# Sixteen constant matmuls ahead of the first pack, and three packs of weights asked for later

## The chip, the cores and the metric

The kernel runs on the 8 cores of one Trainium2 chip. Every core runs the same program on its own data, and no core talks to another. The metric is the device time in microseconds (us) of the slowest of the eight cores. Within a core five engines work side by side: PE (TensorE, matrix multiplies; PEld is its load of weights), DVE (VectorE), ACT (ScalarE), POOL (GpSimd) and SP (SyncE, which here only asks for DMA transfers).

## The reference

A decoder of two layers on x of shape (4, 256, 128), with a context ctx of (4, 64, 128). Six blocks follow each other, each with a residual sum and a layernorm:

```python
x = ln(x + L0_attn(x))          # 16 heads of 8; scores + sigmoid(et_gate)*time_bias + is_gate; softmax
x = ln(x + L0_xattn(x, ctx))    # 16 heads against 64 context rows, with an additive bias
x = ln(x + L0_ffn(x))           # 8 experts, top 2, gelu
x = ln(x + L1_attn(x))          # differential attention: softmax(A1) - lambda * softmax(A2)
x = ln(x + L1_xattn(x, ctx))    # keys and values from the context and from x
x = ln(x + L1_ffn(x))           # 8 experts, top 2, silu, and a shared expert
```

In the first attention the rows of V are taken through a reshape, so that a core's 16 "heads" s are 4 true heads of each of the 4 batches. Everything is in float32.

## The kernel before

**Staging.** All inputs of a core lie in six packs in HBM, one tensor each, 128 partitions wide: `first` (586 KB: x transposed, the first attention's three projections, its biases, gates, the head masks), `second` (320 KB: identity and the window of the time bias), `third` (1025 KB: x for the residual, output projections, all of the second block), `fourth` (2056 KB: the first expert block), `fifth` (1057 KB: differential and second cross attention, routers), `sixth` (3456 KB: the last block's experts). The sync engine's queue asks for the six one behind the other (L481) with no wait between them, each with a semaphore `arrived[p]`; then it asks for 16 small transfers that rearrange a weight of the fifth pack into `d1_w` (L486), and at the end it stores the result.

**The order of work.** A hand-written list `ORDER` names the steps; each engine's block walks it and does its own part of each step, so each engine's instructions are in a fixed order, and the engines meet through semaphores. PSUM has eight banks with `full` and `free` semaphores (class `Banks`).

**The start.** Step `a0_project`: PE waits for `first`, makes q (8 instructions, since each float32 matmul is two) and k for all batches; DVE writes `q_neg` (L1111), ACT `k_all` (L872). DVE makes the first three masked heads (L1145, `QB`), then in `a0_bias` waits for `second` and builds `bias_neg` (L1122). POOL makes the other thirteen masked heads (L1032), but ahead of them in its program stand a row of memsets, a wait for `third`, and five instructions on it (L1013 to L1019).

**The first attention.** Head by head: `scores` on PE (four instructions of 256 columns, 3 banks in turn), `exps` on DVE (L1154, two halves: add bias, find the least) and ACT (L879, two halves: exponential and sum, which raises `exp_new` once a head), `finish` on DVE (L1170, L1172: times the reciprocal, raises `probs_new`), `turn` on PE (L556, four transposes) with the copy out on ACT, and once in four heads `values`. PE's order begins: scores 0, 1, 2, 3, turn 0, scores 4, turn 1, `a0_values` (16 small instructions on the first pack), scores 5, turn 2. DVE's begins: `a0_project`, three masks, `a0_bias`, exps 0, exps 1, finish 0, exps 2, finish 1, exps 3, finish 2, `a0_values` (L1136), exps 4. Scores 3 is the first to need a mask of POOL's.

**Later.** L909 loads ACT's tables: `table Gelu` in the first expert block, `table Exp` ahead of the differential attention, `table Silu` in the last block. `stay_busy` puts matmuls of the identity with itself ahead of some waits of PE (table `BUSY`), with no use for their result.

Of the kernel before, what the change touches and what calls it, by code (L numbers as in the profile page):

```python
# [31 lines left out]
P = 128  # L32
B, T, D = 4, 256, 128
TC = 64
H, HD = 16, 8
# [35 lines left out]
}  # L71
PACK_COLS = {p: sum(w for _, w in parts) for p, parts in PACKS.items()}

def attention(kind, items, mask_ahead):
# [204 lines left out]
SCORES, TURNS, OUTS, REST = (0, 1, 2), (3, 4), (5,), (6, 7)  # L281
# [14 lines left out]
D1_ALONE = 1  # L296


def decoder(nc, I, out):
    with ExitStack() as ctx:  # L300
        def sb(name, shape, dt=F32):
            return ctx.enter_context(nc.sbuf_tensor(name, shape, dt))

        def sem(name):
            return ctx.enter_context(nc.semaphore(name))

        banks = Banks(ctx, nc)
        PS = ctx.enter_context(nc.psum_tensor("PS", [P, 8, 512], F32))
# [98 lines left out]
        x1_spare = sb("x1_spare", [P, 2, X1K], BF16)  # L407
        spare = sb("spare", [P, 1])
        neghalf = sb("neghalf", [P, 1])

        arrived = {p: sem("arrived_" + p) for p in PACKS}
        v_chain = sem("v_chain")
        p_chain = sem("p_chain")
        zeroed = sem("zeroed")
        padded = sem("padded")
        gate_exp = sem("gate_exp")
        masked = sem("masked")
        least_new = sem("least_new")
        exp_new = sem("exp_new")
# [58 lines left out]
        @block.sync  # L478
        def _(sp):
            for p in PACKS:  # L480
                sp.dma_start(packs[p][:, :], I[p]).then_inc(arrived[p], 16)  # L481

            at = sum(w for name, w in PACKS["fifth"][:3])
            for g in range(G4):
                for i in range(G4):
                    sp.dma_start(d1_w[HD * (G4 * g + i):HD * (G4 * g + i + 1), :],  # L486
                                 I["fifth"][STRIP * i:STRIP * i + HD, at + g * D:at + (g + 1) * D]).then_inc(d1_w_in, 16)

            sp.wait_ge(x_new, X_NEW[("f1", 0)])
            sp.dma_start(out, X[:, 0, :]).then_inc(stored, 16)  # L490
            sp.wait_ge(stored, 16)
# [3 lines left out]
        def _(pe):  # L495
            def mm(o, l, r, start=True, stop=True):
                return pe.matmul(o, l, r, start=start, stop=stop, skip_group_check=True)  # L497
# [12 lines left out]
                pe.transpose(PS[:, i, 0:P], src, ident).then_inc(banks.full[i], 1)  # L510

            def a0_project():
                pe.wait_ge(arrived["first"], N_IN)
                for key, w in (("a0_q", V["a0_wq"]), ("a0_k", V["a0_wk"])):
                    i = banks.take(pe, key, REST)
                    for b in range(B):
                        last = mm(PS[STRIP * b:STRIP * (b + 1), i, 0:T], w, xT[:, b, :])
                    last.then_inc(banks.full[i], 1)
# [320 lines left out]
            def f1_down(e):  # L839
                banks.await_read(pe, ("f1_h", e))  # L840
                i = banks.take(pe, ("f1_y", e), YS)
                for t in range(HH):
                    last = mm(PS[:, i, 0:D], hid[:, e % HIDS, t * P:(t + 1) * P], wd[:, e, t, :], t == 0, t == HH - 1)
                last.then_inc(banks.full[i], 1)

            part = {"a0_project": a0_project, "a0_values": a0_values, "scores": scores, "turn": turn, "values": values,
                    "a0_out": a0_out, "x0_context": x0_context, "x0_turn": x0_turn, "x0_query": x0_query,
                    "x0_scores": x0_scores, "x0_probs": x0_probs, "x0_values": x0_values, "x0_back": x0_back, "x0_out": x0_out,
# [242 lines left out]
        def _(dve):  # L1091
            nlink = [0]

            def link(ins):

                nlink[0] += 1
                ins.then_inc(v_chain, 1)
                dve.wait_ge(v_chain, nlink[0])
# [7 lines left out]
                return ap.rearrange("p (h d) -> p h d", d=HD)  # L1106

            def a0_project():
                dve.wait_ge(arrived["first"], N_IN)
                i = banks.await_full(dve, "a0_q")  # L1110
                link(dve.tensor_scalar(q_neg[:, 0, :], PS[:, i, 0:T], V["a0_bq"], -SCALE, ALU.add, ALU.mult))  # L1111
                dve.sem_inc(banks.free[i], 1)
# [327 lines left out]
            def f1_weigh(e):  # L1440
                i = banks.await_full(dve, ("f1_y", e))
                weigh(PS[:, i, 0:D], 0, e, e == E).then_inc(banks.free[i], 1)
                banks.await_read(dve, ("f1_y", e))

            part = {"a0_project": a0_project, "a0_bias": a0_bias, "a0_values": a0_values, "mask": mask_, "exps": exps,
                    "finish": finish, "turn": turn, "add": add, "var": var, "normed": normed,
                    "var_both": var_both, "normed_both": normed_both,
# [110 lines left out]
```

## Time and profile before

| | us |
|---|---|
| median of 3 runs | 209.99 (209.92 to 210.25) |
| the profiled execution | 209.28 |
| span of its slowest core (core 2) | 207.2 |
| spans of its eight cores | 198.9 to 207.2 |

Busy shares of the span on core 2: PE 85%, DVE 57%, ACT 41%, POOL 22%. The DMA engines are busy in the first 32 us and nearly idle afterwards. The profiled execution's time is 2.1 us above its slowest core's span; that is what lies around the span. Times in the rows count from the span's start of the core they are of. The engines' busy shares say little here, since the stages have different limits. What is to be read is when each stage begins on each core, and which wait ends last ahead of it.

### The profile page before, as it was taken

The page shows a single profiled execution, that of the slowest core. Times are in us where ns is not written, and L with a number is a line of the kernel's source. Part 1 is how long each engine was busy: PE and PEld are TensorE (multiplying, and loading weights), DVE is VectorE, ACT ScalarE, POOL GpSimd, SP SyncE. Part 2 cuts the span into 40 slices and gives each one's busy share as a digit, 9 for nine tenths or more (in the row PEclk, how much of TensorE's full clock was granted, in tenths as well). Part 3 has the DMA queues.
Part 4 walks back from the last instruction along what each step waited for, and adds up shares of the span by engine and source line. Part 5 has one row for each costly group of instructions (what it writes and reads, how often), then busy time and mean ns, then how long its engine had stood idle before and what let it go on. Part 6 is the DMA issues. An engine that isn't in the chain of part 4 may idle for free.

```text
span 207.2 us, 4194 instructions; the slowest of 8 cores (198.9 to 207.2 us)
## 1 busy us (share of the span) xinstructions
PE 175.9 (85%) x1540; PEld 125.3 (60%) x1540; DVE 119.1 (57%) x407; ACT 85.0 (41%) x207; POOL 45.0 (22%) x67
## 2 busy tenths in 40 slices
PE   0859989969799898988998998899599988769991
PEld 0538867756589896976434332243198566558891
DVE  0673998863783675554645767721145866544744
ACT  2064678780338622404002573635301555423320
POOL 8176293100201011785700000000013000011001
PEclk9987999999999999999655999999969999999998
DMA  7999970000000000000000000000000000000000
GB/s 191 264 311 332 358 240 6 0 3 3 0 0 5 0 0 3 0 3 2 0 0 0 3 2 0 3 0 0 2 3 0 0 0 3 2 3 0 0 0 13
DMA packets 1283, 9.09 MB, mean 44 GB/s; under 512 B 240, under 2 KB 496, under 8 KB 752
## 3 DMA queue, kind: packets, MB, share of 16 engines
q1 hardware_dynamic: 1264, 8.84, 13.6%
q8 instruction: 12, 0.20, 0.4%
q14 instruction: 7, 0.06, 0.1%
HBM read 8.77 MB, written 0.07 MB: 43 GB/s over the span
## 4 chain that ended last, share of the span: by engine, by line
PE 51%; issue 15%; DVE 14%; ACT 7%; POOL 6%; DMA 5%; SPq 0%; POOLq 0%; DVEq 0%; ACTq 0%
PE PS L497 43%; DMA of_third<-in_third 5%; PE PS L556 3%; POOL QB L1041 2%; ACT PR L879 2%; PE PS L552 2%; POOL QB L1046 1%; ACT PT L863 1%; DVE PR L1154 1%; PE PS L736 1%; DVE QB L1293 1%; DVE d_top L1191 1%; DVE acc L1344 1%; PE PS L510 1%; DVE x_mx L1296 1%
## 5 line engine op out<-in xcount | busy, mean ns | idle before, releaser
L497 PEld LDWEIGHTS PS<-of_second 128*128 128x128 f32 x178 | 23.7, 205 | 11.6 <-issue 7.0
L497 PE MATMUL PS<-of_second 128*128 128x128 f32 x178 | 27.5, 298 | 3.0 <-DVEq L1212 1.1
L1191 DVE TENSOR_REDUCE d_top<-PS 128x2 f32<-128x512 f32 x32 | 20.6, 687 | 14.0 <-PE PS L497 13.9
L497 PE MATMUL PS<-QB,d_qs 32*128 32x512 f32 x64 | 25.4, 773 | 1.9 <-issue 1.5
L1052 POOL TENSOR_TENSOR rstd<-ve,neghalf 128x1 f32<-128x1 f32 x9 | 5.0, 555 | 82.3 <-DVE ve L1235 82.3
L497 PE MATMUL PS<-QB,d_k 32*128 32x512 f32 x64 | 22.4, 683 | 0.0
L497 PE MATMUL PS<-k_all,QB 128*128 128x256 f32 x64 | 19.5, 442 | 2.9 <-POOL QB L1032 2.3
L879 ACT ACTIVATE PR<-PR,least 128x256 f32<-128x256 f32 x32 | 16.0, 501 | 10.4 <-DVE least L1154 10.2
L943 ACT ACTIVATE PR<-PS 128x512 f32<-128x512 f32 x16 | 8.8, 596 | 22.2 <-PE PS L497 22.2
L497 PEld LDWEIGHTS PS<-k_all,QB 128*128 128x128 f32 x64 | 13.2, 225 | 6.2 <-POOL QB L1032 2.7
L863 ACT COPY PT<-PS 128x512 f32<-128x512 f32 (+1 forms) x24 | 13.0, 540 | 4.8 <-PE PS L556 3.1
L497 PEld LDWEIGHTS PS<-QB,d_qs 32*128 32x128 f32 x64 | 8.6, 222 | 10.4 <-issue 6.7
L1154 DVE CUSTOM_DVE_ANT_0 PR<-PS,bias_neg 128x256 f32<-128x256 f32 x32 | 12.0, 417 | 3.1 <-PE PS L497 3.1
L1172 DVE TENSOR_SCALAR PR<-PR,recip 128x256 f32<-128x256 f32 x32 | 13.1, 451 | 0.6
L1056 POOL TENSOR_TENSOR rstd<-ve,neghalf 128x2 f32<-128x2 f32 x2 | 1.4, 710 | 53.3 <-DVE ve L1251 53.3
L556 PE MATMUL PS<-of_second,PR 128*128 128x128 f32 x64 | 10.2, 285 | 2.2 <-issue 1.2
L1032 POOL TENSOR_SCALAR QB<-q_neg,of_first 128x256 f32<-128x256 f32 x13 | 11.9, 934 | 0.0
L943 ACT ACTIVATE PT<-PS 128x512 f32<-128x512 f32 x16 | 8.7, 595 | 7.7 <-PE PS L497 7.7
L497 PE MATMUL PS<-x_keys,QB 128*128 128x319 f32 x32 | 11.4, 449 | 0.3 <-DVE QB L1145 0.2
L889 ACT ACTIVATE PR<-PS,least 128x319 f32<-128x319 f32 x16 | 8.5, 532 | 6.0 <-DVE least L1162 5.9
L556 PEld LDWEIGHTS PS<-of_second,PR 128*128 128x128 f32 x64 | 7.8, 146 | 4.9 <-issue 4.0
L1041 POOL TENSOR_SCALAR QB<-d_k,d_only 128x128 f32<-128x128 f32 x14 | 8.2, 608 | 5.4 <-DVEq L1368 5.4
(206 smaller groups left out, 319.0 us busy)
## 6 DMA issues: line engine op xcount, KB each, us to landing
of_sixth<-in_sixth SPq DMA_DIRECT2D x1, 3456.0 KB, 28.2
of_fourth<-in_fourth SPq DMA_DIRECT2D x1, 2056.0 KB, 16.1
of_fifth<-in_fifth SPq DMA_DIRECT2D x1, 1057.0 KB, 18.9
of_third<-in_third SPq DMA_DIRECT2D x1, 1025.0 KB, 9.8
of_first<-in_first SPq DMA_DIRECT2D x1, 586.0 KB, 4.0
of_second<-in_second SPq DMA_DIRECT2D x1, 320.0 KB, 5.2
d_w<-in_fifth SPq DMA_DIRECT2D x16, 4.0 KB
out<-X SPq DMA_DIRECT2D x1, 64.0 KB, 1.6
```

What stands on the lines that cost most here:

```text
L497: return pe.matmul(o, l, r, start=start, stop=stop, skip_group_check=True)
L556: last = pe.transpose(PS[:, i, kt * T + qt * P:kt * T + (qt + 1) * P], probs(kind, s, qt)[:, kt * P:(kt + 1) * P], ident)
L863: act.copy(dst, src(i)).then_inc(banks.free[i], 1)
L879: last = act.activation(probs(kind, s, qt), probs(kind, s, qt), ACT.Exp, scale=-1.0, bias=least[:, s, qt, 0:1], accum_out=sums[:, s, qt, 0:1])
L889: act.activation(PR[:, s % RING, 0:X1K], PS[:, i, 0:X1K], ACT.Exp, scale=-1.0, bias=least[:, s, 0, 0:1]).then_inc(banks.free[i], 1)
L943: act.activation(d1_probs(g, kt, i), PS[:, k, :], ACT.Exp).then_inc(banks.free[k], 1)
L1032: pool.tensor_scalar(QB[:, s, :], q_neg[:, 0, :], mask[:, m:m + 1], None, ALU.mult).then_inc(masked_p, 1)
L1041: last = pool.tensor_scalar(d1_km[:, g, j, q * P:(q + 1) * P], d1_k[:, g, q * P:(q + 1) * P], d1_only[:, j:j + 1], None, ALU.mult)
L1052: pool.tensor_tensor(rstd[:, q:q + 1], ve[:, q:q + 1], neghalf[:, :], ALU.pow).then_inc(rstd_new, 1)
L1154: last = dve.tensor_tensor_reduce(out=probs(kind, s, qt), in0=PS[:, i, qt * T:(qt + 1) * T], in1=bias_neg[:, qt, :], scale=1.0, scalar=HIG ...
L1172: last = dve.tensor_scalar(probs(kind, s, qt), probs(kind, s, qt), recip[:, s, qt, 0:1], None, ALU.mult)
L1191: last = dve.tensor_reduce(d1_top[:, g % 2, qt, :, STRIP * i + TOP_ROW:STRIP * i + TOP_ROW + 1].rearrange("p j w -> p (j w)"), PS[:, k, :] ...
```

## The change

Two things. The sync engine waits for `exp_new`, which ACT raises once for each head of the first attention, to reach 4 before it asks for the fourth pack, 8 before the fifth, and 16 (all heads) before the sixth; the 16 transfers into `d1_w` stand behind them as before. And a tile `plain` of 128x128 ones is written by DVE as its first instruction; PE waits for it and multiplies it with itself sixteen times into the bank that the q projection takes next, ahead of its wait for the first pack. Nothing reads these results.

```diff
+LATE = {"fourth": 4, "fifth": 8, "sixth": H}
...
+EARLY = 16
...
+        plain = sb("plain", [P, P])
...
+        plain_new = sem("plain_new")
...
         @block.sync
         def _(sp):
             for p in PACKS:
+                if p in LATE:
+                    sp.wait_ge(exp_new, LATE[p])
                 sp.dma_start(packs[p][:, :], I[p]).then_inc(arrived[p], 16)
...
             def a0_project():                       (PE)
+                pe.wait_ge(plain_new, 1)
+                for _ in range(EARLY):
+                    mm(PS[:, REST[0], 0:P], plain[:, :], plain[:, :])
                 pe.wait_ge(arrived["first"], N_IN)
...
             def a0_project():                       (DVE)
+                dve.memset(plain[:, :], 1.0).then_inc(plain_new, 1)
                 dve.wait_ge(arrived["first"], N_IN)
```

## Rows read from the trace of the kernel before

**Rows 1.** Spans and granted clocks by core: the slowest and two others.
```profile
core 1: 198.9 us, clock 0.994
core 2: 207.2 us, clock 0.947
core 7: 203.6 us, clock 0.982
```
**Rows 2.** Instructions on the first pack, core 2: duration ns min/median/max, first and last start.
```profile
L909 ACT ACTIVATE spare<-of_first x3: 203/203/203, 65.1 to 191.3; 128x1 f32<-128x1 f32 x3
L1136 DVE TENSOR_TENSOR a_vals<-PS,of_first x2: 281/286/290, 20.7 to 20.9; 128x128 f32<-128x128 f32 x2
```
**Rows 3.** The same view, core 1.
```profile
L909 ACT ACTIVATE spare<-of_first x3: 203/203/203, 62.2 to 183.1; 128x1 f32<-128x1 f32 x3
L1136 DVE TENSOR_TENSOR a_vals<-PS,of_first x2: 281/286/292, 17.8 to 18.0; 128x128 f32<-128x128 f32 x2
```
**Rows 4.** The same view, core 7.
```profile
L909 ACT ACTIVATE spare<-of_first x3: 203/203/206, 65.8 to 187.8; 128x1 f32<-128x1 f32 x3
L1136 DVE TENSOR_TENSOR a_vals<-PS,of_first x2: 281/286/291, 19.7 to 19.9; 128x128 f32<-128x128 f32 x2
```
**Rows 5.** Chain that ended last, core 2: start us, us, what.
```profile
1.66 9.81 DMA of_third<-in_third
...
21.95 0.87 PE PS L497 x4
...
151.18 6.46 PE PS L497 x44
```
**Rows 6.** Timeline of PE, core 2: start us, us, what, idle before and its releaser.
```profile
4.83 1.94 PE L497 MATMUL PS<-of_first 128*32 128x256 f32 x16 [4.83 <-DMA of_first<-in_first]
7.36 4.61 PE L497 MATMUL PS<-k_all,QB 128*128 128x256 f32 x12 [0.59 <-DVE QB L1145]
...
14.31 2.07 PE L497 MATMUL PS<-k_all,QB 128*128 128x256 f32 x4 [2.34 <-POOL QB L1032]
...
18.69 1.87 PE L497 MATMUL PS<-of_first 128*128 128x32 f32 x16
```
**Rows 7.** Timeline of PE, core 1.
```profile
7.24 5.41 PE L497 MATMUL PS<-k_all,QB 128*128 128x256 f32 x12 [0.60 <-DVE QB L1145]
```
**Rows 8.** Timeline of POOL, core 2.
```profile
11.54 0.46 POOL L1013 TENSOR_TENSOR x_fb<-of_third 128x128 f32<-128x128 f32 x1 [5.79 <-DMA of_third<-in_third]
...
13.33 2.75 POOL L1032 TENSOR_SCALAR QB<-q_neg,of_first 128x256 f32<-128x256 f32 x3
```
**Rows 9.** Timeline of DVE, core 2.
```profile
6.06 0.48 DVE L1111 TENSOR_SCALAR q_neg<-PS,of_first 128x256 f32<-128x256 f32 x1 [6.06 <-PE PS L497]
...
8.24 0.55 DVE L1122 TENSOR_SCALAR bias_neg<-of_second,gates_ 128x512 f32<-128x512 f32 x1
...
9.60 0.42 DVE L1154 CUSTOM_DVE_ANT_0 PR<-PS,bias_neg 128x256 f32<-128x256 f32 x1 [0.81 <-PE PS L497]
...
13.99 0.88 DVE L1172 TENSOR_SCALAR PR<-PR,recip 128x256 f32<-128x256 f32 x2
```
**Rows 10.** Stretches of core 2: busy (x) by engine, granted clock, DMA share, GB/s.
```profile
14.60:18.00 3.40, 3.40 (x11) 2.79 (x11) 1.83 (x8) 1.14 (x4) 3.40 (x5) 0.53 0.96 295
...
99.90:113.60 13.70, 12.73 (x40) 5.44 (x41) 6.43 (x11) 1.08 (x2) 2.64 (x2) 0.51 0.00 0
```
**Rows 11.** DMA issues of core 2: KB, us from issue to landing.
```profile
of_sixth<-in_sixth SPq DMA_DIRECT2D x1, 3456.0 KB, 28.2
...
of_first<-in_first SPq DMA_DIRECT2D x1, 586.0 KB, 4.0
```
**Rows 12.** First uses of packs four and six, and the exponentials of attention one, core 2.
```profile
L497 PE MATMUL PS<-of_fourth,fT x4: 248/256/256, 66.1 to 79.0; 128*128 128x8 f32 x4
...
L497 PE MATMUL PS<-fT,of_sixth x72: 275/275/356, 189.3 to 201.0; 128*128 128x128 f32 x72
...
L879 ACT ACTIVATE PR<-PR,least x32: 492/499/512, 10.4 to 43.7; 128x256 f32<-128x256 f32 x32
```

## The prediction, made before the changed kernel was run

> **What bounds the kernel now.** I read the spans by core first. The slowest core sets the time, and it stands well above the others: 207.2 us against 203.6 and 198.9 [rows 1]. The eight cores run one program, so I asked where they part. Two instructions serve as milestones on every core: DVE's `a0_values` (L1136, early in the first attention) and ACT's table loads (L909, the first of them in the first expert block, the last in the last block). On core 1 they start at 17.8, 62.2 and 183.1 and the span ends at 198.9: stages of 44.4, 120.9 and 15.8 us [rows 1, 3]. On core 2 they start at 20.7, 65.1 and 191.3, end 207.2: 44.4, 126.2 and 15.9 [rows 1, 2]. On core 7: 19.7, 65.8, 187.8, end 203.6: 46.1, 122.0 and 15.8 [rows 1, 4]. So from L1136 to the end an undisturbed core takes 181.1 us. Core 2 takes 186.5; the 5.3 more lie in the stretch from 99.9 to 113.6 us, where its granted clock is 0.51, that is the lower level of 1.2 GHz instead of 2.4 [rows 10]. Ahead of L1136 core 2 is 2.9 us behind core 1. The change touches only what is ahead of L1136 (and transfers that land long before their use, below), so the question is: when does L1136 start, on the core that turns out slowest?
>
> **The start, read in order.** PE's first matmul starts at 4.83 us, when `first` has landed (asked for at 0.74, 4.0 us to landing) [rows 6, 11]. Scores 0 to 2 are 12 instructions of 256 columns. They take 5.41 us on core 1 and 4.61 on core 2 [rows 6, 7], 0.45 and 0.38 each; four of the same kind later take 0.87, 0.22 each [rows 5]. So PE runs at half speed here, though no clock change is recorded so early: the durations are the evidence. On core 1 the clock did not rise within the 5.41 us of unbroken scores. On core 2 it did: n instructions at 0.435 and 12-n at 0.22 in about 4.45 us give n = 8, some 3.6 us of scores.
>
> Then PE has nothing until 14.31: it waits 2.34 us for POOL's first mask [rows 6]. POOL waited for the third pack, which landed at 11.47 (1.66 + 9.81), works on it from 11.54 to 13.33, and a mask takes 0.92 (three in 2.75) [rows 5, 8]: landing to mask, 2.84. After the idle time core 2's clock is 0.53 in 14.6 to 18.0 [rows 10], and its scores 3 take 2.07 instead of some 1.0 us [rows 6]. That early fall is why core 2 is worst at L1136.
>
> **The dummies.** DVE has nothing else to do at 0.74 us; a memset of 128x128 is an estimate of 0.2 (DVE writes 256 columns with arithmetic in 0.48 [rows 9]). PE starts at about 1.1. Sixteen float32 matmuls are 32 instructions. At the upper clock 44 such take 6.46, 0.147 each [rows 5]; at the lower I take half of the 0.43 of a 256-column one, 0.215. With the clock low throughout they end at 1.1 + 32 x 0.215 = 8.0. With a rise after the 3.6 us that core 2 needed, 17 are done, and 15 x 0.147 = 2.2 remain: 6.9. With a rise just after the 5.4 us of core 1, 25 are done and 7 x 0.147 = 1.0 remain: 7.5. I take 7.5, the nearer to the middle. Call the start of the q projection A. It was 4.8 on core 2; it becomes 7.5 (6.9 to 8.0), since the dummies are **longer than the wait** that they fill. This is a cost of 2.7 us on a core whose first pack lands early.
>
> The Trainium skill ("TensorE: Matmul & The Clock Gate", Part 1) says that the throttled clock is the default state and that activity releases it. The trace agrees: halved speed at the first matmuls, full speed after some microseconds of scores.
>
> **From A to L1136, at the upper clock.** DVE is now the longer chain. q_neg started 1.23 after A (6.06 - 4.83), and 0.4 of it was half-speed PE: now A+0.8. From q_neg to the end of bias_neg 2.73 (8.24 + 0.55 - 6.06) [rows 9]: A+3.5. Scores 0 start at A+1.7 (before 2.53 [rows 6], less half of the projection's 1.7 at half speed) and end ahead of that, and the 12 instructions end at A+1.7+2.6 = A+4.3. Exps 0 on DVE is two of some 0.35 (0.42 with overlap [rows 9]): A+4.2; exps 1 to A+4.9. ACT's two exponentials of 0.5 [rows 12] end at A+5.3. Finish 0 is 0.16 and 0.88 when POOL works beside it [rows 9]: A+6.4; exps 2 to 7.1; finish 1 to 8.2. Turn 1 then takes 0.44 and `a0_values` 1.7 (1.87 with its tail [rows 6]): A+10.4. So L1136 starts at **A + 10.4 = 17.9**, 17.3 to 18.4 by the bounds of A; I take 18.0.
>
> **The third pack.** Scores 3 can start at A+4.3 = 11.8, so the mask should be there by then, that is `third` landed by 9.0; later masks cost only from the point where the chain mask, scores 3 (0.87), turn 0, scores 4, turn 1, `a0_values` (4.5 in all) ends later than 18.0: landing after 18.0 - 4.5 - 2.84 = 10.7. Bounds: unchanged, 11.5; or as if only the first three packs were moved at the mean rate. All six, 8500 KB, are in at 3.35 + 28.2 = 31.6 [rows 11]; less 1.5 us ahead of the first byte that is 283 KB/us, and the first three are 1931 KB: 6.8 + 1.5 = 8.3. I take the middle, 9.9. So the change removes the 2.34 us wait down to perhaps 0.9, and the early fall of the clock with it, since PE keeps working nearly without a hole from 1.1 us on.
>
> The Trainium skill ("DMA: Bandwidth & Descriptors", "Queues, rings and completion order") says that a queue's descriptors are consumed in ring order on each DMA engine. By that, packs four to six stand behind the third and could not hold it up, and the landing stays at 11.5. That is the second case below; no row of one kernel alone decides it.
>
> **The late packs.** Head 3's exponential ends about a quarter of the way through the stage (10.4 to 44.2 [rows 12]), near 17 to 19 us: pack four lands some 2056/283 + 2 = 9 later, by 28, and is first used at 66.1 [rows 12]: 38 us of cover. Pack six is asked for at about 44, lands by 44 + 12 + 2 = 58, and is used at 189.3 [rows 12]. Pack five lies between. The 16 small transfers follow behind the sixth and are used by the output of the differential attention, ahead of 150 us. SP has no other work until the store at the end, so nothing queues behind its waits. The memset is DVE's first instruction, ahead of a wait of 4 us: nothing. `exp_new` is only read once more. Cost of all these: 0, between 0 and 0.1. If the cover were gone, each would cost its landing's delay in full.
>
> **The sum.** For core 2, with its 186.5 us behind L1136 unchanged: 20.7 becomes 18.0, less 2.7. The profiled execution, 207.2 + 2.1 = 209.28, becomes 206.6. The median of the runs was 0.7 above the profiled execution, so **207.3**. Cores like core 1 gain nothing (17.8 to 18.0): the change pulls the eight starts together, near the best.
>
> **Rivals.**
> 1. *Forecast*, 207.3: chance 0.60. One of eight cores again meets a long fall of the clock in the differential attention. For it: nothing there is changed, and a clock change is met by other cores too (core 7's 122.0 against 120.9 [rows 3, 4]).
> 2. *The third pack comes no sooner.* L1136 at 11.5 + 2.84 + 4.5 = 18.8 on core 2, up to the 19.7 that core 7 has now [rows 4]: a gain of 1.0 to 1.9. 208.6. Chance 0.14.
> 3. *No core meets the long fall.* Then the slowest is like core 7: 18.0 + 183.9 = 201.9, with 2.1 and 0.7: 204.7. For it: where the clock falls differs from core to core, and the shifted start may miss it. Chance 0.12.
> 4. *The slowest core usually starts like core 1*, so that only its clock is lost, and what the start gives goes to others: 210.0. Against: it needs the long fall to spare every core that starts as late as cores 2 and 7 [rows 2, 4]. Chance 0.07.
> 5. *Slower: the clock is not up when the dummies end*, nor during the scores, so they only delay. Then A is 8.0 and core 1's cold 13.1 us (17.8 - 4.7) follow: L1136 at 21.1, 0.4 behind core 2 now, more if PE waits and the clock falls again: 211. It decides if scores 0 to 2 still take over 4.8 us. Against it: 6.9 us of dummies are more than either core needed [rows 6, 7]. Chance 0.07.
>
> **How the numbers follow.** The range reaches from case 3 to the outer end of case 2, 204.5 to 209.3, and leaves out cases 4 and 5, 0.14 in all, with the tails. About 0.2% (0.4 us) is what a measurement of this kernel can tell from no change. Faster by more: cases 1 and 3 and most of 2, 0.82. Within it: case 4 and a tail of 2, 0.10. Slower: case 5 and a tail of 4, 0.08.
>
> **What would show it.** On every core the dummies from about 1.1 us, 32 instructions, ending at 6.9 to 8.0; the q projection right behind, also where the first pack landed at 4.8; scores 0 to 2 in 2.6 to 2.8 us; no wait of over 1 us for POOL's first mask, `third` landed by 10.7; L1136 at 17.3 to 18.7 on all eight cores, within 1.5 us of each other, where they were 2.9 apart; then 44.4 and 120.9 on undisturbed cores; packs four to six landed by 28, 36 and 58 with no wait for them. I am wrong if L1136 moves by less than 1 us on the slowest core, if a stage behind it changes its length on undisturbed cores, or if the long fall of the clock comes or goes with the change and not by chance.

## The result, and the profile after

| | before | after |
|---|---|---|
| median | 209.95 us (207.96 to 210.25, 4 runs) | 207.23 us (206.91 to 209.04, 4 runs) |
| ratio | | 0.9857 (95% interval 0.9823 to 0.9891) |
| the profiled execution | 209.28 | 206.91 |
| span of its slowest core | 207.2 (core 2) | 205.1 (core 7) |
| a0_values of DVE starts, eight cores | 17.8 to 20.7 us | 17.5 to 18.8 us |

Forecast were 207.3 us and a start of 18.0. Beside other kernels, with more runs, the same two kernels differ by less: see e5. Ratios compare only executions near each kernel's fastest, medians take all of them (beside e1 to e4 the kernel before had one at 205.13 us, which only the ratios feel), and means of core spans leave out the few executions in which a core had a mean clock under 0.93.

The changed kernel, spans by core (one of the five without a fall of the clock ahead of 190 us, and two of the three with a long one, the slowest last), against [rows 1]:

```profile
core 0: 200.1 us, clock 0.995
...
core 3: 204.6 us, clock 0.953
...
core 7: 205.1 us, clock 0.955
```

Its milestones, the instructions on the first pack, against [rows 2 to 4]; first core 0, then core 7 (L924 is the table load that was L909, L1152 the a0_values that was L1136):

```profile
L924 ACT ACTIVATE spare<-of_first x3: 202/203/203, 63.2 to 184.2; 128x1 f32<-128x1 f32 x3
L1152 DVE TENSOR_TENSOR a_vals<-PS,of_first x2: 280/286/292, 18.8 to 19.0; 128x128 f32<-128x128 f32 x2
```
```profile
L924 ACT ACTIVATE spare<-of_first x3: 203/203/204, 63.0 to 189.3; 128x1 f32<-128x1 f32 x3
L1152 DVE TENSOR_TENSOR a_vals<-PS,of_first x2: 281/286/292, 18.7 to 18.9; 128x128 f32<-128x128 f32 x2
```

Core 0: 18.8, then 44.4, 121.0 and 15.9 us. Core 7: 18.7, 44.3, 126.3 and 15.8. So the stages behind L1152 are what they were, the slowest core is again one with the long fall of the clock, and what moved is the start: core 2 had 20.7.

The start on core 7, PE's timeline, against [rows 6, 7]:

```profile
1.05 6.09 PE L509 MATMUL PS<-plain 128*128 128x128 f32 x32 [1.05 <-DVE plain L1124]
7.07 1.07 PE L509 MATMUL PS<-of_first 128*32 128x256 f32 x16
8.99 2.83 PE L509 MATMUL PS<-k_all,QB 128*128 128x256 f32 x12 [0.85 <-DVE QB L1161]
13.97 1.13 PE L509 MATMUL PS<-k_all,QB 128*128 128x256 f32 x4 [2.15 <-POOL QB L1047]
```

The sixteen matmuls run from 1.05 to 7.1 us and the projection stands right behind. Scores 0 to 2 take 2.83 us where they took 4.61 and 5.41: the clock is up. But what they save is lost again: PE then waits **2.15 us** for POOL's first mask, nearly as long as core 2 did before. On six of the eight cores this wait is 1.3 to 2.15 us, where the prediction asked for under 1 us on every core. POOL and the third pack on the same core, against [rows 5, 8]:

```profile
11.22 0.46 POOL L1028 TENSOR_TENSOR x_fb<-of_third 128x128 f32<-128x128 f32 x1 [5.48 <-DMA of_third<-in_third]
...
12.89 3.75 POOL L1047 TENSOR_SCALAR QB<-q_neg,of_first 128x256 f32<-128x256 f32 x4
```
```profile
of_sixth<-in_sixth SPq DMA_DIRECT2D x1, 3456.0 KB, 14.1
...
of_third<-in_third SPq DMA_DIRECT2D x1, 1025.0 KB, 9.5
```

The third pack lands at 1.66 + 9.5 = 11.2 us here, and between 9.7 and 11.2 over the cores (before: 10.2 to 12.4). The late fall, in a stretch of core 7 and the same stretch of core 0, against [rows 10]:

```profile
97.90:111.60 13.70, 12.73 (x38) 5.44 (x41) 6.56 (x11) 1.09 (x2) 2.77 (x2) 0.50 0.00 1
```
```profile
97.90:111.60 13.70, 12.30 (x67) 5.42 (x66) 10.99 (x18) 4.50 (x8) 2.91 (x2) 1.00 0.01 1
```

PE is busy for 12.7 and 12.3 of 13.7 us in both, at 1.2 GHz in the one and 2.4 in the other, with 38 matmul instructions against 67.

### The profile page after: what moved, and what is told of

Same layout as the page of the kernel before. It is cut to its first block, busy times and chain, and to the rows that moved or that the text cites. A ratio compares the mean times of both kernels' runs of the same rounds, so it can differ in the third digit from the quotient of the medians.

```text
span 205.1 us, 4259 instructions; the slowest of 8 cores (199.9 to 205.1 us)
## 1 busy us (share of the span) xinstructions
PE 177.7 (87%) x1572; PEld 128.5 (63%) x1572; DVE 119.3 (58%) x408; ACT 85.0 (41%) x207; POOL 45.0 (22%) x67
## 4 chain that ended last, share of the span: by engine, by line
PE 51%; issue 15%; DVE 14%; ACT 7%; POOL 6%; DMA 5%; SPq 0%; POOLq 0%; DVEq 0%; ACTq 0%
PE PS L509 43%; DMA of_third<-in_third 5%; PE PS L571 3%; POOL QB L1056 2%; PE PS L567 2%; ACT PR L894 2%; POOL QB L1061 2%; DVE PR L1170 1%; PE PS L751 1%; DVE QB L1309 1%; ACT PT L878 1%; DVE d_top L1207 1%; DVE acc L1360 1%; PE PS L522 1%; DVE x_mx L1312 1%
## 5 line engine op out<-in xcount | busy, mean ns | idle before, releaser
L509 PEld LDWEIGHTS PS<-of_second 128*128 128x128 f32 x178 | 23.5, 204 | 11.6 <-issue 7.0
L1207 DVE TENSOR_REDUCE d_top<-PS 128x2 f32<-128x512 f32 x32 | 20.6, 687 | 14.0 <-PE PS L509 13.9
L509 PE MATMUL PS<-k_all,QB 128*128 128x256 f32 x64 | 16.4, 387 | 3.0 <-POOL QB L1047 2.1
L509 PEld LDWEIGHTS PS<-QB,d_qs 32*128 32x128 f32 x64 | 8.7, 224 | 10.4 <-issue 6.7
L509 PEld LDWEIGHTS PS<-k_all,QB 128*128 128x128 f32 x64 | 11.1, 190 | 5.1 <-POOL QB L1047 2.5
L509 PE MATMUL PS<-x_keys,QB 128*128 128x319 f32 x32 | 11.4, 449 | 0.3 <-DVE QB L1161 0.3
## 6 DMA issues: line engine op xcount, KB each, us to landing
of_sixth<-in_sixth SPq DMA_DIRECT2D x1, 3456.0 KB, 14.1
```

The costliest lines, as they stand in the source:

```text
L1207: last = dve.tensor_reduce(d1_top[:, g % 2, qt, :, STRIP * i + TOP_ROW:STRIP * i + TOP_ROW + 1].rearrange("p j w -> p (j w)"), PS[:, k, :] ...
```

## Experiments

Kernels that ran on the same chip share the runs of the kernel before. Since the slowest of eight cores sets the time and the clock's falls differ from execution to execution, two more numbers are given: where L1152 (a0_values) starts on the eight cores of the profiled execution, with how many of them had a fall of the clock ahead of 20 us, and how many cores, over all executions, had a mean granted clock under 0.96.

| kernel | median us (runs) | before beside it | a0_values, us | early falls | cores under 0.96 |
|---|---|---|---|---|---|
| e1 dummies only | 209.15 (12) | 208.18 | 17.7 to 22.9 | 5 of 8 | 29 of 96 |
| e2 late packs only | 207.69 (12) | 208.18 | 17.6 to 19.2 | 0 | 26 of 96 |
| e3 ten dummies | 208.39 (7) | 208.18 | 17.1 to 21.1 | 5 | 33 of 56 |
| e4 masks before third | 206.68 (12) | 208.18 | 17.4 to 18.5 | 0 | 39 of 96 |
| e5 the changed kernel | 208.94 (12) | 209.28 | 18.0 to 20.5 | 4 | 31 of 96 |
| e6 two dummies alone | 206.91 (10) | 209.28 | 17.5 to 20.4 | 1 | 0 of 80 |
| e7 24 dummies | 209.77 (6) | 209.28 | 19.3 to 20.7 | 0 | 9 of 48 |
| e9 masks first, late packs | 206.99 (12) | 208.74 | 17.2 to 19.4 | 0 | 31 of 96 |
| e10 masks first, dummies | 206.97 (12) | 208.74 | 17.9 to 18.9 | 0 | 46 of 96 |
| e11 masks first | 207.46 (12) | 208.74 | 17.1 to 19.7 | 0 | 32 of 96 |
| e8 masks first, two dummies alone | 210.23 (6) | 208.74 | 17.7 to 19.0 | 0 | 8 of 48 |
| e12 the same again | 216.15 (8) | 208.16 | 17.8 to 18.9 | 0 | 12 of 64 |

The kernel before had 81 of 240, 55 of 168, 86 of 232 and 26 of 88 cores under 0.96 beside these, and medians of 208.16 to 209.28 over 91 runs: the 209.95 of the first four was high. In its own profile one core of eight had an early fall. In 89 of the 91 runs at least one of its cores was under 0.96, so the slowest core nearly always carries a long fall, and what the start is worth shows only where that core also starts late.

### e1: the matmuls alone

```diff
-LATE = {"fourth": 4, "fifth": 8, "sixth": H}
+LATE = {}
```


> The sixteen constant matmuls stay, packs four to six are asked for at once, as in the kernel before. Theory A (both parts give something: the matmuls raise the clock and the held-back packs bring the third pack some 0.7 us sooner): the third pack lands at 10.2 to 12.4 us as before, POOL's first mask is 2.8 later, DVE's a0_values 4.7 after that, so 17.8 to 19.9 us; no early fall of the clock; the slowest core 19.9 + 186.5, time about 208.3. Rival B (the third pack's landing doesn't depend on the packs behind it): the third pack lands at 9.7 to 11.2, time as the changed kernel, 207.2.

Median 209.15, ratio 1.0012 (0.9959 to 1.0065). The third pack landed at 10.1 to 12.8 us, so rival B is out: it lands later with the packs behind it. Over all profiles the effect is small: 11.0 us on average in the four with all packs asked for at once (9.9 to 12.8; before, e1, e10, e11), 10.5 in the ten with them held back (9.6 to 11.4). But both theories missed the main thing. PE's timeline of core 0:

```profile
1.05 5.21 PE L509 MATMUL PS<-plain 128*128 128x128 f32 x32 [1.05 <-DVE plain L1124]
6.19 1.07 PE L509 MATMUL PS<-of_first 128*32 128x256 f32 x16
8.11 2.83 PE L509 MATMUL PS<-k_all,QB 128*128 128x256 f32 x12 [0.85 <-DVE QB L1161]
15.64 2.08 PE L509 MATMUL PS<-k_all,QB 128*128 128x256 f32 x4 [4.70 <-POOL QB L1047]
17.50 1.06 PE L571 MATMUL PS<-of_second,PR 128*128 128x128 f32 x4
```
and a stretch of it:
```profile
14.30:20.90 6.60, 5.26 (x16) 4.34 (x17) 1.83 (x8) 1.59 (x6) 5.87 (x8) 0.50 1.07 350
```

The faster scores end at 10.9 us, PE waits 4.70 us for the mask, and the clock falls to 1.2 GHz still within the wait, at 14.2 us, for 6.8 us; the row is a stretch inside it. a0_values starts at 22.9 us, on this core and on core 6, later than on any core before the change: there, a core whose third pack landed nearly as late (12.4 us against 12.8) had 19.9. For the start of such a core, raising the clock early and then leaving PE without work is **worse than never raising it**. On the whole time the runs show no difference: the mean of all core spans is 202.7 us against 202.6 for the kernel before beside it.

### e2: the late packs alone

The diff takes the memset, the wait and the loop of sixteen out of the changed kernel.

> Packs four to six are held back, the constant matmuls and their memset are gone. Theory A: the q projection starts with the first pack at 4.6 to 7.0 us, the first three heads' scores take 5.2 to 5.4 us at the lower clock; the third pack lands at 9.7 to 11.2; a0_values of DVE at 17.3 to 19.2 us, and later on a core whose clock falls once more early; time 207.5 to 208.5. Rival B: third pack at 10.2 to 12.4, time 209 to 210. Rival C (the gain is that of the matmuls alone, by the clock): time 209.5 to 210.

Median 207.69, ratio 0.9998 (0.9954 to 1.0041); the mean of all core spans is 202.0 us against 202.6. The third pack landed at 9.6 to 11.1 us. Core 0:

```profile
5.93 1.93 PE L509 MATMUL PS<-of_first 128*32 128x256 f32 x16 [5.93 <-DMA of_first<-in_first]
8.46 6.39 PE L509 MATMUL PS<-k_all,QB 128*128 128x256 f32 x16 [0.60 <-ACT k_all L884]
14.69 0.60 PE L568 MATMUL PS<-of_second,PR 128*128 128x128 f32 x4
```

Scores 0 to 3 take 6.39 us, most of it at the lower clock, without a hole: at that speed PE comes to the mask just when it is ready. So it is on six of the eight cores; on the other two PE waits 0.31 and 1.18 us. There is no early fall on any core, and a0_values starts at 17.6 to 19.2, within 0.5 us of the changed kernel's first profile without any of the matmuls. Rival C (all from the matmuls) is out.

### e3: ten instead of sixteen

```diff
-EARLY = 16
+EARLY = 10
```


> Ten constant matmuls instead of sixteen, the rest as in the changed kernel. They end at about 5.3 us at the lower clock (1.06 + 20 x 0.213), before most first packs. Theory A (the third pack binds on most cores, the length of the matmuls hardly matters): a0_values on the cores with a late third pack stays at 18.6, those which were bound by DVE (18.8) fall to 18.2; time 206.8 to 207.2. Rival D (the matmuls' overrun of 1.5 to 3 us is paid in full): a0_values 1.0 to 1.5 us sooner on all cores, time 206.0. Rival E (ten are too few to raise the clock before the scores): scores 0 to 2 take over 4 us again, time 207.5 to 208.5.

Median 208.39, ratio 1.0092 (1.0050 to 1.0134). Scores 0 to 2 took 2.83 us on all eight cores, so rival E is out; rival D is out as well. Core 6:

```profile
7.59 2.83 PE L509 MATMUL PS<-k_all,QB 128*128 128x256 f32 x12 [0.85 <-DVE QB L1161]
13.64 2.08 PE L509 MATMUL PS<-k_all,QB 128*128 128x256 f32 x4 [3.23 <-POOL QB L1047]
```

An earlier start only makes the wait for the mask longer, 3.23 us, and the clock fell on five of eight cores. a0_values went up to 21.1. My expectation for theory A had left out the fall. The early falls are not all of this kernel's loss: 33 of its 56 cores were under 0.96, against 81 of 240 of the kernel before beside it, and why the later long fall came so often is open.

### e4: the masks ahead of the third pack

```diff
+            for _, s in mine[:AHEAD]:          # AHEAD = 4, heads 3 to 6
+                masked_head(s)
             pool.wait_ge(arrived["third"], N_IN)
```


> The changed kernel, and POOL makes its first four masked heads ahead of its wait for the third pack instead of behind it and the five instructions on it. Theory A: PE's wait of 0.4 to 2.2 us for the first mask is gone, but DVE's chain ends at the start of the q projection + 11.1, 17.5 to 18.8 us, which is where it stands on the cores with an early third pack: a gain of 0 to 0.3 us, time 206.9 to 207.2. Rival F (the wait for POOL's mask is paid in full): a gain of 1 us or more, time 206.0.

Median 206.68, eleven of twelve runs in 206.3 to 207.5; the kernel before beside it had 208.18 (ratio 1.0027, 0.9997 to 1.0057). Core 3:

```profile
8.57 3.88 PE L510 MATMUL PS<-k_all,QB 128*128 128x256 f32 x16 [0.85 <-DVE QB L1166]
13.89 0.63 PE L572 MATMUL PS<-of_second,PR 128*128 128x128 f32 x4 [1.44 <-DVE PR L1193]
```

The wait for POOL is gone; PE waits 1.44 us for DVE instead, for the first head's `finish`, and a0_values starts 11.2 us after the projection (6.65 to 17.9) on every core. As theory A said the best start hardly moves, but the worst one does: 18.5 at most, and no early fall. Its time fits that: in the eleven runs the slowest core has a mean clock of 0.952 to 0.955, the long fall alone.

### e5: the changed kernel again

> The changed kernel itself, beside the others on one chip. a0_values of DVE at 17.5 to 18.8 us on all eight cores; a long fall of the clock in the differential attention on some core; time 206.9 to 207.5. If the tight start was luck of the first profile, some core shows an early fall and a0_values after 19.5.

Median 208.94 (206.00 to 209.86), beside 209.28 of the kernel before: ratio 0.9986 (0.9915 to 1.0056). The tight start **was luck**. Four of eight cores show the early fall. Core 3, PE's timeline, a stretch of it, and its milestone:

```profile
8.73 2.83 PE L509 MATMUL PS<-k_all,QB 128*128 128x256 f32 x12 [0.85 <-DVE QB L1161]
14.16 1.78 PE L509 MATMUL PS<-k_all,QB 128*128 128x256 f32 x4 [2.60 <-POOL QB L1047]
15.73 1.06 PE L571 MATMUL PS<-of_second,PR 128*128 128x128 f32 x4
16.59 1.68 PE L509 MATMUL PS<-k_all,QB 128*128 128x256 f32 x4
```
```profile
14.50:17.90 3.40, 3.40 (x12) 2.76 (x11) 2.51 (x9) 1.69 (x8) 3.40 (x5) 0.50 0.02 5
```
```profile
L1152 DVE TENSOR_TENSOR a_vals<-PS,of_first x2: 282/287/292, 20.5 to 20.7; 128x128 f32<-128x128 f32 x2
```

It is core 2's picture from before the change: a wait of 2.6 us, then 3.4 us at half clock, a0_values at 20.5. With the long fall later on the same core its span is 207.1. The wait's length alone does not decide whether the clock falls. Core 1 of this profile waited less, and its clock fell for 3.4 us from about 14 us; e3's core 5 waited longer, and its clock held:

```profile
12.87 1.13 PE L509 MATMUL PS<-k_all,QB 128*128 128x256 f32 x4 [1.87 <-POOL QB L1047]
...
14.27 1.88 PE L509 MATMUL PS<-k_all,QB 128*128 128x256 f32 x4
```
```profile
13.74 1.13 PE L509 MATMUL PS<-k_all,QB 128*128 128x256 f32 x4 [2.86 <-POOL QB L1047]
...
15.14 1.03 PE L509 MATMUL PS<-k_all,QB 128*128 128x256 f32 x4
```

The runs of the changed kernel lie in two groups: in the four of 206.0 to 207.4 us the slowest core has a mean clock of 0.953 to 0.956 (the long fall alone), in the eight of 208.9 to 209.9 one of 0.945 to 0.947, as core 3 here with both falls. What remains of the change on the average is smaller than at the slowest core of a lucky execution: the mean of all core spans is 202.3 us (96 of them) against 202.8 for the kernel before beside it (160).

### e6: more work for PE in the later stage

```diff
-D1_ALONE = 1
+D1_ALONE = 2
```


> The changed kernel with D1_ALONE 2 instead of 1: in each of the ten steps of the differential attention in which PE has only one kind of scores to make, two constant matmuls instead of one. Theory A (the slowest core is the one whose clock falls for 13.7 us or more in that stage, which costs 5.2 us, and more work on PE there holds the clock): no long fall on any core, undisturbed cores up to 3 us longer (10 steps x 0.3), the slowest core 1 to 4 us shorter, time 203.5 to 206. Rival G (the fall has nothing to do with what PE does there): long falls on as many cores, all 1 to 3 us longer, time 208 to 210.

Median 206.91 (205.02 to 207.38), ratio **0.9885** (0.9842 to 0.9929) against the kernel before, and 2.0 us under the changed kernel beside it. Not one of 80 cores had a mean clock under 0.96, where the changed kernel had 31 of 96. Two of its cores:

```profile
core 0: 201.1 us, clock 0.986
core 1: 205.4 us, clock 0.969
```

Cores with a mean clock over 0.989 have a median span of 201.4 us against 200.2: the ten steps cost 1.2 us, not 3; that most of the second dummy lies beside waits is my guess. Only the long falls are gone: in the profile seven of eight cores still have shorter ones, of 3.4 to 6.8 us, between 104 and 152 us. Core 1 is slow through its early fall and two such late ones, so this kernel still has the start's fault, and its median lies above theory A's 203.5 to 206. The mean of all core spans is 202.8 us against the changed kernel's 202.3: e6 makes the average core slower and the slowest one faster.

### e7: twenty-four

```diff
-EARLY = 16
+EARLY = 24
```


> The changed kernel with 24 constant matmuls ahead of the first pack instead of 16. The eight more take 2.4 us at the upper clock. Theory A (start of the q projection + 11.1 is what binds once the third pack is there): a0_values 1.2 to 2.4 us later, 19.0 to 21.1 on all cores, time 209. Rival H (POOL's first mask, by the third pack, still binds): a0_values stays at 18.6, time 207.2.

Median 209.77 (204.45 to 210.58, 6 runs), ratio 0.9865 (0.9749 to 0.9982); the time is inconclusive. The start is not: a0_values at 19.3 to 20.7 us, and on cores 2, 5 and 6 PE waits for DVE where it had waited for POOL:

```profile
10.70 2.83 PE L509 MATMUL PS<-k_all,QB 128*128 128x256 f32 x12 [0.85 <-DVE QB L1161]
13.95 1.10 PE L509 MATMUL PS<-k_all,QB 128*128 128x256 f32 x4 [0.43 <-DVE least L1170]
```

Theory A's chain: here the projection's start + 11.6 us, between 11.0 and 11.7 over the cores. There is no early fall here either; the wait for the mask is 0.3 to 1.3 us where there is one.

### e8, e12: both repairs

```diff
+            for _, s in mine[:AHEAD]: masked_head(s)
-D1_ALONE = 1
+D1_ALONE = 2
```


> Masks before the third pack (as in e4) and D1_ALONE 2 (as in e6) together, on the changed kernel. Theory A: a0_values at 17.4 to 18.6 on all cores, no early fall of the clock, no long fall late; undisturbed cores near 201.4, the slowest 203 to 204, time 205.0 to 205.8, the best of all. Rival: the one undoes the other, and time stays at 206.5 or more.

> The kernel of e8 once more, since only three of its six timed runs were undisturbed. Theory A: time 205.3 to 206.0, no core under a mean clock of 0.96, no early fall, undisturbed cores near 201.5; 1.2% or more below the kernel before. Rival: 206.5 or more, and the three runs near 205.5 were luck.

Six of fourteen runs took 205.5 to 205.7 us, the closest group of the study (ratios 0.9865, 0.9775 to 0.9955, and 0.9873, 0.9795 to 0.9950). The other eight took 214.8 to 221.7, with two or four cores of a die at a mean clock of 0.80 to 0.89, so that the medians are 210.23 and 216.15. Every other kernel had at most two such runs in twelve, the kernel before five in 91, and e6, with the same two dummies, none in ten. Whether this kernel brings them on, by more work of PE on all cores, I could not settle, and I would not ship it.

### e9, e10, e11: with the mask wait gone, what is each part worth?

e9 is e4 without the matmuls, e10 is e4 with all packs asked for at once, e11 is e4 with neither part of the change.

> Masks before the third pack, packs four to six held back, no constant matmuls. Theory A (with the wait for the mask gone, the matmuls are worth little: they end at 6.2 to 7.8 us, later than most first packs, and give back the clock): scores 0 to 2 at 5.2 us again, a0_values at 16.9 to 19.3, spread as the first packs' landings are; time 206.5 to 207.5. Rival C (the matmuls carry the gain): a0_values after 18.5 on all cores, time 208 or more.

> Masks before the third pack, the sixteen constant matmuls, packs four to six asked for at once. Theory A (held-back packs work only through the third pack's landing, which nothing waits for now): as e4, a0_values at 17.4 to 18.6 on all cores, no early fall, time 206.5 to 207. Rival I (the transfers cost the engines something beside the landing): a0_values or the 44.4 us behind it longer by over 0.3 us, time 207.5 or more.

> Masks before the third pack on the kernel before, without either part of the change. Theory A: as e9, a0_values at 16.9 to 19.6, no early fall of the clock; time 206.8 to 207.8, 1 us or more below the kernel before beside it, so that the change's parts have little left to give. Rival: 208 or more, each part of the change is needed.

Medians 206.99, 206.97 and 207.46 beside 208.74; ratios 0.9895 (0.9838 to 0.9951), 0.9950 (0.9903 to 0.9997) and 0.9931 (0.9889 to 0.9973). All beat the kernel before; among themselves they can't be told apart. e10 landed its third pack at 9.9 to 12.2 us, and a0_values starts at 17.9 to 18.9, on every core 11.2 us behind the projection as in e4, with 44.4 us behind it: the held-back packs act on the start through the third pack's landing and nothing else, and rival I is out. e11 moves four masks ahead of one wait in POOL's program and gains 0.7% without either part of the change.

## Why the prediction was right, and where not

**The time** was right to 0.1 us, but that is luck twice over: the repeat of e5 had a median of 208.94, and in the first measurement errors of the steps cancel. On the slowest core a0_values starts at 18.7, not 18.0 (+0.7); the rest of its span is 186.4 against 186.5. The profiled execution lies 1.8 us above the span, not 2.1 (-0.3), and the median 0.3 above the profiled execution, not 0.7 (-0.4).

**The dummies.** Right: start at 1.05, end between 6.4 and 7.7 us (forecast 6.9 to 8.0; on two cores, and on five of e5's, sooner than the bound, the clock having risen earlier), full clock behind them, the projection held back on cores with an early first pack. The memset took 0.17 us on DVE. The e2 and e1 timelines show side by side what the matmuls do to the scores: 6.39 us for 16 instructions without them, 2.83 for 12 with them. The Trainium skill ("TensorE: Matmul & The Clock Gate", Part 1) says that the default state is the throttled one and that activity releases it; these traces agree.

**From A to L1136.** A + 10.4 was to be the bound. Where the third pack is early (core 0) it is A + 11.2 (7.6 to 18.8). DVE's finish 1 ends at A + 8.6, not 8.2, since bias_neg ends 0.2 later and finish 0 waits 0.5 us for ACT; and turn 1 with `a0_values` takes 2.6 from there, not 2.1. That term was mis-sized by 0.8.

**The third pack.** I took 9.9 of a range from 8.3 to 11.5. It landed at 9.7 to 11.2, 10.5 on average, against 11.2 before. Four cores were past the point of 10.7 that I had given as the one from which it decides. On two of them L1136 is the first mask + 4.7, as forecast (core 7: 14.0 + 4.7), on the other two + 5.0. Over all fourteen profiles the landing is 0.5 us sooner on average with the packs held back, and the latest is 11.4 instead of 12.8. So later transfers of the same queue do cost an earlier one something, but less than the middle of my bounds had it, 1.6 us. The Trainium skill ("DMA: Bandwidth & Descriptors", "Queues, rings and completion order") says that descriptors are consumed in ring order on each DMA engine. By that alone the gain would be nothing; the measurement decides.

**The step that failed** is "So the change removes the 2.34 us wait down to perhaps 0.9, and the early fall of the clock with it, since PE keeps working nearly without a hole from 1.1 us on". The scores ended where the prediction had them: at 11.8 us (forecast A + 4.3 with A at 7.5; core 7 had A + 4.75 with A at 7.07). The mask did not. It was to be there at 9.9 + 2.84 = 12.7 us; with the pack landing at 11.2 it was there at 13.9. So the wait stayed: 2.15 us on core 7, 2.60 on e5's core 3, 4.70 in e1. It stays all the more where the dummies end sooner, since scores of half the length bring PE to the mask sooner. The early fall came back on four of eight cores in e5, behind waits of 1.9 to 2.9 us; that the first profile had none, with six waits of 1.3 to 2.15 us, was luck. On e5's slowest core a0_values started at 20.5, 0.2 sooner than core 2 before. That is under the 1 us which the prediction itself had named as a sign of being wrong. The gain of 1.4% of the first measurement is therefore the change at its best; beside it in e5 it was 0.1% (from 0.6% slower to 0.9% faster).

**The rivals.** The long fall did come on three cores, as in case 1. It comes with both kernels at about a third of the cores (31 of 96 and 55 of 168 beside each other), so it is by chance and not by the change; e6 shows that what PE does in that stage decides whether it comes. Case 5 expected a late start from a clock that stays low; the first part of the change alone does start late on two cores (e1, 22.9 us), but since the clock **rises and falls again**.

**The late packs** landed by 28.5, 33.6 and 56.5 us (forecast 28, 36, 58), the sixth in 14.1 us instead of 28.2, with no wait for any of them.

## What to carry to other kernels

Before an engine is made faster ahead of a wait, put the releaser of that wait on the same time line: here the repair was four instructions of POOL moved ahead of a wait that they never needed (e4, e11), and filling PE's idle time made it longer instead. Dummies helped in the stage in which the clock fell (e6), not in a hole that only comes ahead of one (e1). And where eight cores each may meet a fall of the clock, read every core's milestones over several executions: the slowest core of one profile is a draw, not a property.

## What was not expected of the hardware

The clock fell for 13.7 us on a PE that was busy for 12.7 of them, in a stage whose matmuls are mostly on 32 rows, with one dummy of the full array between. In the 13.7 us ahead of the fall the same core 7 was as busy as core 0, whose clock held:

```profile
84.20:97.90 13.70, 12.11 (x134) 9.64 (x134) 7.16 (x19) 2.95 (x5) 10.71 (x16) 1.00 0.01 2
```
```profile
84.20:97.90 13.70, 12.10 (x136) 9.63 (x134) 7.02 (x19) 2.95 (x5) 10.72 (x17) 1.00 0.01 2
```

With two dummies the long fall was gone, 0 of 80 cores against 31 of 96. So a busy PE in the profile doesn't tell that its clock will hold. Whether it is the number of instructions or how much of the array they fill that held it, no run here separates. And an early rise can be lost around one wait: after 1.87 us without work on e5's core 1 and 2.60 on its core 3, while 2.15 us on the first profile's core 7 and 2.86 on e3's core 5 passed without a fall.
